# One round of a fused attention and feed-forward kernel, its work reordered on five engines

**Profiler page.** How to read it: one execution, slowest core, us unless ns; L and a number is a source line. 1 busy time by engine, 2 the same in 40 slices (tenths; PEclk the granted TensorE clock), 3 DMA queues, 4 the chain that set the end, 5 groups by cost and what they waited for, 6 DMA issues and landing times. The chain is left out here.

```text
span 2265.3 us, 68490 instructions
## 1 busy us (share of the span) xinstructions
PE 2004.4 (88%) x29232; PEld 1123.7 (50%) x29232; DVE 1337.6 (59%) x1930; ACT 1411.7 (62%) x2454; POOL 1194.9 (53%) x556
## 2 busy tenths in 40 slices
PE   7899999686998989989899899998988889989885
PEld 5566665232455444554445544555444554445542
DVE  1377777536566655566555665656656566566653
ACT  3366666255676666766667666666666666666643
POOL 1000000203775757757577575775757767577630
PEclk9899999788999999999999999999999999999988
DMA  3000000013233322333223332233322333223301
GB/s 113 0 2 2 1 2 1 0 51 72 57 95 76 93 50 58 95 77 86 56 59 96 76 86 55 60 95 76 86 53 63 95 77 81 53 67 77 76 2 38
DMA packets 49071, 133.53 MB, mean 59 GB/s; under 512 B 15316, under 2 KB 18688, under 8 KB 46976
## 3 DMA queue, kind: packets, MB, share of 16 engines
q1 hardware_dynamic: 48768, 129.15, 23.1%
HBM read 26.34 MB, written 2.10 MB: 13 GB/s over the span
## 5 line engine op out<-in xcount | busy, mean ns | idle before, releaser
L913 POOL TENSOR_TENSOR part<-part,rot 128x1024 f32<-128x1024 f32 x192 | 457.0, 2380 | 395.2 <-DMA part<-raw 395.2
L920 POOL TENSOR_TENSOR qk<-part,qk 128x1024 f32<-128x1024 f32 x184 | 438.4, 2383 | 9.0
L1010 PE MATMUL ps_b<-wvo,xs 128*32 128x512 f32 x3072 | 385.0, 601 | 12.5 <-ACT vw L1290 9.1
L1431 DVE TENSOR_TENSOR qk<-ps_a,rot 128x512 f32<-128x512 f32 x384 | 259.1, 685 | 147.6 <-ACT raw L1268 99.6
L1268 ACT ACTIVATE raw<-ps_a 128x512 f32<-128x512 f32 x384 | 225.4, 587 | 173.3 <-PE ps_a L976 169.8
L1290 ACT ACTIVATE vw<-ps_b 128x512 f32<-128x512 f32 x384 | 223.4, 594 | 162.4 <-PE ps_b L1010 161.8
L926 POOL TENSOR_TENSOR prob<-prob,sinv 128x1024 f32<-128x1024 f32 x96 | 183.8, 1914 | 168.2 <-DVE sinv L1479 168.1
L1271 ACT ACTIVATE sqr<-raw 128x512 f32<-128x512 f32 x384 | 242.3, 631 | 36.4 <-ACT raw L1268 1.5
L976 PE MATMUL ps_a<-xs_hi,wqk_hi 128*128 128x512 f32 x384 | 176.4, 459 | 43.2 <-DVE qk L1431 39.9
L1079 PE MATMUL ps_o<-vw,probT 128*32 128x128 f32 x5952 | 195.3, 279 | 14.4 <-ACT probT L1300 9.7
L1079 PEld LDWEIGHTS ps_o<-vw,probT 128*32 128x32 f32 x5952 | 168.7, 112 | 70.4 <-ACT probT L1300 51.7
(11 more groups left out here) (182 smaller groups left out, 3410.0 us busy)
## 6 DMA issues: line engine op xcount, KB each, us to landing
part<-raw SPq DMA_DIRECT2D x768, 128.0 KB, 2.3
w_load<-in_b_wqk SPq DMA_DIRECT2D x6, 1024.0 KB, 5.1
rot<-in_b_rot SPq DMA_DIRECT2D x6, 1024.0 KB, 4.9
w_load<-in_b_wvT SPq DMA_DIRECT2D x6, 512.0 KB, 3.6
w_load<-in_b_wo SPq DMA_DIRECT2D x6, 512.0 KB, 4.5
w<-in_b_w SPq DMA_DIRECT2D x6, 342.0 KB, 3.0
w<-in_b_w SPq DMA_DIRECT2D x6, 171.0 KB
a_up<-in_x SPq DMA_DIRECT2D x4, 256.0 KB, 4.1
```

What stands on the lines that cost most here:

```text
L913: nc.gpsimd.tensor_tensor(part[:, s, :, :], part[:, s, :, :], rot[:, side, 1:2, :].broadcast_to([P, 2, T]), ALU.mult).then_inc(pool_sin.ha ...
L920: nc.gpsimd.tensor_tensor(qk[:, c:c + 2, WIN:], part[:, s, :, :], qk[:, c:c + 2, WIN:], ALU.add)\
L1010: mm = nc.tensor.matmul(ps_b[32 * j:32 * j + 32, w % 2, :], xs[:, r % 2, w * WIN:(w + 1) * WIN], wvo[:, j, :, :].rearrange("p g n -> p (g ...
L1431: nc.vector.tensor_tensor(qk[:, ORDER[i], WIN:], ps_a[:, 1, i % 2, :], rot[:, side, 0, :], ALU.mult)\
```

**Starting point.**

| what | value |
|---|---|
| time, median of 3 runs | 2265.81 us (2263.5 to 2271.12) |
| the profiled execution | 2267.07 us, span 2265.3 us |
| TensorE busy (matmul) | 2004.4 us, 88% of the span |
| ScalarE, VectorE, GpSimd busy | 1411.7, 1337.6, 1194.9 us |
| the first block, 0 to 485 us | TensorE 430.2 us busy |
| one ordinary round, 1117.9 to 1188.1 us | TensorE 62.9 of 70.2 us busy, granted clock 1.00 |

**Computes.**

```python
for i in range(6):                      # DEPTH
    x = attn_layer(shift_tokens(x), ...) + x
    x = ffn_layer(shift_tokens(x), ...) + x
# shift_tokens: the upper 64 channels move one token down
# attn_layer: 16 heads of 64; q, k l2-normalised per head, scaled, rotated;
#   attention within windows of 32 tokens over the own and the window before; @ Wo
# ffn_layer: layer norm, W1, a * gelu(gate), W2
```

**Change tried.** In a round the heads' norm sums, the last projection chunks, the last two value windows and the last exponential take other places in the engines' lists. The shifted input `xs` is no longer copied by ScalarE but written by four transfers of SyncE, ahead of the third swap. GpSimd divides group 3 before it adds in the fourth swapped pair. The semaphores are raised by GpSimd instead of SyncE in both halves. The prologue of the stack interleaves the norms with the first scores and the last windows, and `weight_bank` gives the first layer's weight products two more banks. The diff is cut to these parts.

```diff
 # both halves: SyncE -> GpSimd, at the start of the block
+                for s in signals:
+                    pool.sem_inc(s.handle, s.per)
 # SyncE
+                def shift(r):
+                    if r >= 2:
+                        sp.wait_ge(pe_vw.handle, pe_vw.at(r - 1, 0))
+                        sp.wait_ge(pool_xs.handle, pool_xs.at(r - 2, 1))
+                    if r >= NB:
+                        sp.wait_ge(dve_ff.handle, dve_ff.at(r - NB + 1, 0))
+                    for n in range(4):
+                        rows, late = slice(32 * n, 32 * n + 32), n // 2
+                        sp.dma_start(xs[rows, r % 2, late:], xT[rows, batch_at(r, T - late)])\
+                            .then_inc(xs_in[r % 2].handle, 16)
...
+                        if j == 2 and 0 < r < ROUNDS - 1:
+                            shift(r + 1)
 # GpSimd, slot
+                    divide(r, 3)
                     rotated(rn, 3)
-                    divide(r, 3)
 # TensorE, front: before, norms(0, 0) to norms(0, 3) in a row
+                    norms(0, 0)
+                    norms(0, 1)
+                    scores(0, 0, 0)
+                    scores(0, 0, 1)
+                    norms(0, 2)
+                    for w in range(NW - HELD, NW):
+                        weighted_values(0, w)
+                    norms(0, 3)
 # TensorE, slot
-                    scores(r, 0, 0)
-                    scores(r, 0, 1)
-                    for w in range(NW - HELD, NW):
-                        weighted_values(r, w)
-                    chunks(2, 4)
+                    else:
+                        scores(r, 0, 0)
+                        scores(r, 0, 1)
+                        weighted_values(r, NW - 2)
+                    chunks(2, 3)
+                    if r:
+                        weighted_values(r, NW - 1)
+                    chunks(3, 4)
                     scores(r, 1, 0)
                     scores(r, 1, 1)
                     chunks(4, 6)
                     turn(r, 0)
+                    pe.wait_ge(dve_ff.handle, dve_ff.at(r, 0))
+                    head_sums(rn, 0)
                     scores(r, 2, 0)
                     scores(r, 2, 1)
                     chunks(6, 8)
                     values(r, 0)
-                    pe.wait_ge(dve_ff.handle, dve_ff.at(r, 0))
-                    head_sums(rn, 0)
                     head_sums(rn, 1)
...
                     turn(r, 2)
-                    chunks(14, NC)
                     head_sums(rn, 2)
+                    chunks(14, 15)
                     values(r, 2)
+                    chunks(15, NC)
                     turn(r, 3)
 # ScalarE, slot
-                    chunks(2, 3)
                     exps(r, 0)
-                    chunks(3, 6)
+                    chunks(2, 6)
...
-                    chunks(10, 14)
+                    chunks(10, 13)
                     exps(r, 3)
                     keep_T(r, 2)
-                    chunks(14, NC)
+                    chunks(13, NC)
...
                     if rn + 1 < ROUNDS:
-                        shift(rn + 1)
                         high_part(rn + 1)
 # VectorE, slot (maxima and differences of round 0 are in the prologue)
-                    maxima(r, 0)
+                    if r:
+                        maxima(r, 0)
+                    if r:
+                        differences(r, 0)
                     cos(1, 2)
-                    differences(r, 0)
-                    cos(2, 3)
                     totals(r, 0)
-                    cos(3, 4)
+                    cos(2, 4)
...
-                        cos(4 * g, 4 * g + 2)
+                        cos(4 * g, 4 * g + 4 - g)
                         totals(r, g)
-                        cos(4 * g + 2, 4 * g + 4)
+                        cos(4 * g + 4 - g, 4 * g + 4)
```

More of the change, by code:

```diff
@@ L248, in _ @@
                     sp.dma_start(dst[:], d[src]).then_inc(consts_in, 16)
-                for s in signals:
-                    sp.sem_inc(s.handle, s.per)
                 sp.dma_start(w_load[:].rearrange("p c n -> p (c n)"), d["b_wqk"][0, :, :]).then_inc(w_in["wqk"], 16)
@@ L770, in second_half @@
         pool_rot, pool_wqk = sig("pool_rot", 4), sig("pool_wqk", 2)
-        act_xs, pool_xs = sig("act_xs", 3), sig("pool_xs", 1)
+        xs_in = [sig("xs_in%d" % n, 16 * 4) for n in range(2)]
+        act_xs, pool_xs = sig("act_xs", 1), sig("pool_xs", 1)
         pe_qk, act_raw, act_sqr, pe_n2 = sig("pe_qk", NC), sig("act_raw", NC), sig("act_sqr", NC), sig("pe_n2", NQUAD)
@@ L792, in second_half @@
         f_out = sig("f_out", 32)
-        signals = [v for v in list(locals().values()) if isinstance(v, Signal)] + swapped
+        signals = [v for v in list(locals().values()) if isinstance(v, Signal)] + swapped + xs_in
         def rounds(front, slot, last):
@@ L807, in before, with weight_bank @@
             return last + 1
+        def weight_bank(l, j):
+            return ps_a[:, 1 if l else 1 - j // 2, j % 2, :]
         def norm_bank(i):
@@ L815, in _ @@
             def _(sp):
[L816 to L820, removed]
                 def load(dst, name, l):
@@ L861, in front @@
                 def front():
+                    shift(0)
+                    shift(1)
+                    sp.dma_start(x1, xT[:]).then_inc(x1_out, 16)
                     load_ffn(0)
@@ L885, in _ @@
             def _(pool):
+                for s in signals:
+                    pool.sem_inc(s.handle, s.per)
+                pool.sem_inc(pool_wqk.handle, pool_wqk.per)
+                pool.sem_inc(pool_rot.handle, pool_rot.per)
                 def tables(l):
@@ L903, in low_part @@
                 def low_part(r):
-                    pool.wait_ge(act_xs.handle, act_xs.at(r, 3))
+                    pool.wait_ge(act_xs.handle, act_xs.at(r, 1))
                     pool.wait_ge(pe_qk.handle, pe_qk.at(r, 0))
@@ L970, in project @@
                         pe.wait_ge(pool_wqk.handle, pool_wqk.at(r // NB, 2))
-                        pe.wait_ge(act_xs.handle, act_xs.at(r, 3))
+                        pe.wait_ge(act_xs.handle, act_xs.at(r, 1))
                         pe.wait_ge(pool_xs.handle, pool_xs.at(r, 1))
@@ L992, in value_weights @@
                         pe.wait_ge(dve_cos.handle, dve_cos.at(l * NB, NC if l else 0))
-                    if j >= 2:
+                    if j >= 2 and l:
                         pe.wait_ge(act_wvo.handle, act_wvo.at(l, j - 1))
@@ L997, in value_weights @@
                         c = 2 * g + j // 2
-                        mm = nc.tensor.matmul(ps_a[:, 1, j % 2, g * P:(g + 1) * P], wvT[half, c, :], wo[half, c, :],
+                        mm = nc.tensor.matmul(weight_bank(l, j)[:, g * P:(g + 1) * P], wvT[half, c, :], wo[half, c, :],
                                               start=g == 0, stop=g == NG - 1, skip_group_check=True)
@@ L1128, in front @@
                         value_weights(0, j)
-                    pe.wait_ge(act_wvo.handle, act_wvo.at(0, 4))
+                    pe.wait_ge(act_wvo.handle, act_wvo.at(0, 2))
                     for i in range(NC):
@@ L1136, in front @@
                     head_sums(0, NQUAD - 1)
-                    for q in range(NQUAD):
-                        norms(0, q)
+                    norms(0, 0)
[6 more added lines that the diff above has]
+                    norms(0, 3)
                 def slot(r):
@@ L1151, in slot @@
                     if r == 0:
-                        pe.wait_ge(dve_qk.handle, dve_qk.at(r, NC))
+                        pe.wait_ge(dve_qk.handle, dve_qk.at(r, NC - 2))
                         chunks(0, 2)
-                    scores(r, 0, 0)
-                    scores(r, 0, 1)
-                    for w in range(NW - HELD, NW):
-                        weighted_values(r, w)
-                    chunks(2, 4)
+                    else:
[6 more added lines that the diff above has]
+                    chunks(3, 4)
                     scores(r, 1, 0)
@@ L1246, in shifted @@
                     nc.scalar.activation(dst[64:P, 1:T], xT[64:P, batch_at(r, T - 1)], ACT.Copy).then_inc(done.handle, 1)
[L1248 to L1253, removed]
                 def high_part(r):
-                    act.wait_ge(act_xs.handle, act_xs.at(r, 2))
+                    act.wait_ge(xs_in[r % 2].handle, xs_in[r % 2].at(r // 2, 16 * 4))
                     act.wait_ge(pe_qk.handle, pe_qk.at(r, 0))
@@ L1275, in keep_weights @@
                     act.wait_ge(pe_vw.handle, pe_vw.at(l * NB, 0))
-                    nc.scalar.activation(wvo[:, j, :, :].rearrange("p g n -> p (g n)"), ps_a[:, 1, j % 2, :], ACT.Copy)\
+                    nc.scalar.activation(wvo[:, j, :, :].rearrange("p g n -> p (g n)"), weight_bank(l, j), ACT.Copy)\
                         .then_inc(act_wvo.handle, 1)
@@ L1332, in front @@
                     act.wait_ge(c_ok, 4)
-                    shift(0)
                     high_part(0)
@@ L1336, in front @@
                         keep_weights(0, j)
```

(19 more changed lines are left out.)

**Estimate beforehand.** TensorE was taken to set a round's time, so removed waits shorten it. 1.6 + 1.0 = 2.6 us in each of 23 slots, 60 us, plus 4 at the start and 3 in the prologue: 67 us, so 2200 us (2184 to 2228).

**After the run.** Change in run time: -3.3%.

The kernel after takes 2191.12 us (median of 4 runs, 2189.78 to 2196.72) beside 2266.4 us of the kernel before: 75.3 us less, a ratio of 0.9671 with an interval of 0.9647 to 0.9694. It is inside the range that was given; 67 us had been summed up.

What follows compares the result with a forecast made beforehand.

Steps and rivals of the forecast that it cites:

- Group 3: End of a round's scores: the last transposes' 1.73 us and chunk 14's 0.79 us waits go, part given back.
- The head: Start of a round: ends about 0.2 us later; first transposes still wait for GpSimd, held by the swap's DMA.
- The tail: End of a round: without ScalarE's two shift copies, waits of 0.67 us (norms) and about 0.4 (window) go; 1.0 us a slot.
- Start and prologue: Before the rounds: ScalarE no longer stands until 11.21 us, some 4 us; scores and windows between prologue norms, 3 more.
- The way to slower: SyncE's four added transfers hold later swaps, GpSimd falls about 3 us behind every round; about 2270 us; chance of slower 0.05.

**Why the prediction was nearly right, and where it failed.**

The kernel became 75.3 us faster, 2191.1 us in place of 2266.4 us, where 67 us and 2200 us had been forecast. The main cause is that TensorE no longer waits for GpSimd's division of the exponentials: in the 22 slots from the stack's first to its last but one feed-forward sum this wait falls from 51.5 to 3.8 us, out of a fall of 62.3 us of all its idle time. The largest edit behind it is that GpSimd divides group 3 before it adds in the fourth swapped pair. With that one exchange undone the kernel took 2239.0 us, 48 us more; made alone in the kernel before, it gave 25.4 us.

- **Group 3** (the last of the four groups of scores in a round). Forecast: the last transposes lose their wait of 1.73 us and chunk 14 its 0.79 us, and 0.7 us come back as a wait for the squares of chunk 15: 1.8 us a slot, 41 us. All edits of group 3 put into the kernel before gave 35.4 us, 25.4 of them from the exchange alone. The mechanism held, the new wait included (0.54 us a slot); a second new one, 0.27 us for the copied transposes, was not foreseen.
- **The head** (the start of a round, with its first exponential and sum moved ahead). This is the step that failed. The prediction had the first transposes wait on GpSimd "which hangs on the swap's DMA", so the head could give nothing and might cost 0.2 us a slot. With the old order of the head put back (the first norm sums kept behind the first transposes) the kernel took 2210.6 us, 19.5 us more: in 22 slots 5.5 us are idle time and 14.2 us longer matmuls, these in nine slots whose granted clock fell. The rows ahead of the prediction come from a slot that they call ordinary, but it opens a layer. There SyncE's queue holds the load of a small vector that waits for the feed-forward sum (started at 1122.24 us), and the swaps stand behind it, though their inputs were copied by 1120.77 us:

```profile
1123.02 0.35 SPq L826 DMA_DIRECT2D vec<-in_b_vec  x1
1123.47 26.76 SPq L858 DMA_DIRECT2D part<-raw  x22
```

  So GpSimd gets the swapped pair late and divides at 1130.50 us, without a pause behind it:

```profile
1128.12 2.36 POOL L913 TENSOR_TENSOR part<-part,rot 128x1024 f32<-128x1024 f32 x1 [22.49 <-DMA part<-raw]
```

  In the next slot of the same trace, which opens no layer, GpSimd has its pair at 1195.35 us and then idles for the sum on VectorE:

```profile
1195.35 2.38 POOL L913 TENSOR_TENSOR part<-part,rot 128x1024 f32<-128x1024 f32 x1 [15.93 <-DMA part<-raw]
1200.92 1.91 POOL L926 TENSOR_TENSOR prob<-prob,sinv 128x1024 f32<-128x1024 f32 x1 [3.19 <-DVE sinv L1479]
```

  In the 17 slots that open no layer GpSimd idles 0.65 to 3.4 us for this sum, so the earlier first exponential and sum bring the first transposes forward, by 0.52 us in the slot that was compared. What the forecast said stays true only of the slots that open a layer: the 3.8 us that are left are four waits there. The Trainium skill's page "DMA: Bandwidth & Descriptors", in "Anatomy of one DMA — SWDGE (gpsimd) path", says that a wait on a semaphore is served on the issuing engine before the transfer is dispatched. On SyncE's queue the trace agrees: the vector's load starts at 1123.02 us, as the sum ends, and the first swap at 1123.47 us.
- **The tail.** Forecast: 1.0 us a slot, 23 us, from taking two copies off ScalarE ahead of the layer norm's root. With these copies put back the kernel took 2203.4 us, 12.3 us more, a little over half. The wait for a value window (0.41 us) is gone, but of the norms' 0.67 us only about half is: 0.32 us stay.
- **Start and prologue.** Forecast 4 and 3 us. The first block gives 5.4 us, since ScalarE's first copy starts at 5.73 us in place of 11.21 us. The reordered prologue gives 1.2 us up to the first transposes of the stack (74.4 us in place of 75.6 us after the first weight product). In all traces this stretch is 72.6 to 74.4 us with the new prologue and 74.5 to 75.6 us with the old, so the 1.2 us are good to about 1 us. At these first transposes TensorE now waits 4.0 us for GpSimd, which this time does hang on its first swap: it idles 23.0 us until 553.91 us. The forecast left this wait out.
- **The way to slower.** The four transfers on SyncE's queue did not hold GpSimd back: it waits 0.24 and 0.73 us for its second and third pair in the slot at 1160 us, and the copies put back on ScalarE made the kernel slower, not faster.

The parts come to 35.4 + 19.5 + 12.3 + 5.4 + 1.2 = 74 us, close to the 75.3 us. Some were taken alone and some undone, and 14 of the 19.5 us are clock, so they need not add up. That 67 us came near 75.3 us is in part luck: group 3 and the tail were put too high by some 6 and 11 us, and the head, forecast to cost about 5 us, was worth up to 19.5.

**What to carry to other kernels.**

Before a wait is written off as bound by a transfer, read it in several rounds: the round that opens a layer had other loads in the queue and showed another releaser than three rounds in four. In a list that one engine works through in order, put the operation that the busiest engine waits for ahead of one that nobody needs soon; here a swap of two lines gave 25 us. And count what an edit hides next: the wait for the last squares was there as soon as chunk 15 had moved.

**What the hardware showed.**

A short wait of TensorE can cost more than itself. With the old order of the head put back, waits of 1.24 and 0.48 us (other lengths in slots that open a layer), close together behind a fully busy stretch, were followed in nine of 22 slots by a granted clock that fell to 1.2 GHz for a few microseconds, and these slots were 1.2 to 2.5 us longer. With the division put back behind the addition, seven of eight falls followed the single wait of about 1.86 us at the last transposes, and the 22 slots had 17 us more of busy time. Other slots with the same waits had no fall, and what decides it stays open.

The falls went with the order of the head. In the four kernels with the old order (the kernel before, the exchange alone in it, all of group 3 in it, and the kernel after with the old order) 7, 5, 8 and 9 of the 22 slots have a fall within their first 18 us; in the three with the new order one slot has one in all, and the kernel after shows none between 600 and 2100 us. In the kernel before, the slots with a fall are 0.9 to 1.2 us longer on average than others of their kind, so an estimate of some 7 of the 75.3 us is clock. The busy time of the 22 slots differs by only 2.4 us between before and after, so this stays an estimate.

The Trainium skill's page "TensorE: Matmul & The Clock Gate", in "HAM oscillation — how this bites in real kernels", tells of a kernel whose clock falls at every wait for its data. Here it fell in some slots and not in others that had the same two waits, so the trace agrees in kind only.
